# Attention of a two-layer graph kernel: scores by 64-row matmuls of two heads, and one 2048-wide clip for both tiles of both heads

## The chip, the cores and the metric

The kernel runs on all 8 cores of one Trainium2 chip. Each core takes one of the 8 graphs of the batch and computes it alone. The metric is device time in microseconds of the slowest core. The median of three runs of the kernel before is 549.26 us (548.69 to 553.57).

## The reference

Two graph layers over x (8 x 2048 nodes x 256 features) with one adjacency matrix (2048 x 2048 of 0 and 1, about 1% ones). Each layer is added to its input and normalised.

```python
# layer 0: 4 heads of 64, masked attention within chunks of 256 keys
scores = einsum('bhnd,bhjcd->bhnjc', q, kc) / sqrt(64)
scores = clip(scores, -10, 10)
scores = where(mask == 0, -10, scores)
attn = softmax(scores, axis=-1)          # over the 256 keys of one chunk
ctx = einsum('bhnjc,bhjcd->bhnd', attn, vc)   # summed over 8 chunks
x = layernorm(x + layernorm(ctx @ Wo.T + bo + x) * gamma + beta)
# layer 1: one head, e = leaky_relu(s1[n] + s2[m]), masked, softmax over all 2048 nodes
x = layernorm(x + softmax(e) @ (x @ W))
```

## The kernel before, in words

All engines are programmed by hand, each with its own list of instructions; semaphores join them. Values that need more than half precision are kept as two fp16 parts, a value and a rest, and multiplied in several passes.

**Stages.** First comes the projection of x to Q, K and V in four blocks of 512 nodes (`qk`, `v`; ScalarE's `qk_value` L559 writes the fp16 value, VectorE's `qk_rest` L760 the rest). Then first-layer attention, four blocks of 512 queries, in which the output projection, the layer norms and the transposes of one block run beside the next block. Then the second layer (`gat`), which the change leaves as it is but for names of buffers.

**One step of attention** is one head and one chunk of 256 keys (two tiles of 128 keys) for 512 queries. A block has 4 x 8 = 32 steps (`STEPS`), the four blocks 128. Keys lie on partitions, queries on columns. In a step:

- TensorE's `score` (L1161) makes two tiles of 128 x 512 scores. A head has 64 features; K1 holds the value in one half of the 128 partitions and the rest in the other, Q likewise, and K2 is K1 with its halves swapped. One matmul with K1 and one with K2 give all four products of values and rests. The swap is made by DMA (`swap_k`, L338, queue of SyncE).
- VectorE's `clip` (L786) takes max(-CLIP) and min(limit) over both tiles, 128x1024 from PSUM. `limit` is the mask as a bf16 upper bound, key tile by key tile for all 2048 queries.
- ScalarE's `exps` (L574) takes the exponential in place.
- For products in fp16, the part that bf16 cuts off a probability is made as a rest in fp16, on VectorE (`rest`, L796, the even tile of chunks 0, 3 and 6) or on GpSimd (`rest`, L426, the odd tile of six chunks). Those nine of 16 tiles (`SPLIT_TILES`) are multiplied by `pv` (L1176) in three fp16 matmuls (L1198 to L1200), the other seven in one of f32 (L1202), which the trace shows as two records.
- `pv` runs three steps after its scores (`LAG`). VectorE's `recip` (L808) and `scale` (L814) divide by the sum that stands in column 64; GpSimd's `accumulate` (L416) adds the result to `ctxs`.

PSUM has four banks for S (two steps of scores), two for O (two steps of products) and two for C (mask transposes and everything of the block before). So scores of one step can be made while the clip reads those of the step before.

**What sets the order** are lists of steps written out by hand: `pe_mix`, `dve_mix`, `pool_mix` place the output projection and the layer norms of the block before; `ADJ_STEPS` the transposes of the next block's mask; `MASK_STEPS` the conversion of the mask for the second layer; `pool_adj` the loads of the last mask block, which GpSimd issues. Every engine works strictly down its list. VectorE's is, for one step: clip, the rest of the step before, reciprocal and scaling of three steps before, then what `dve_mix` holds.

```python
for r, K in enumerate((K1, K2)):
    last = pe.matmul(S[:, s % 2, i, :], lhsT=K[:, h, m * P:(m + 1) * P], rhs=Q[:, n, h, :],
                     start=r == 0, stop=r == 1)
```

Of the kernel before, what the change touches and what calls it, by code (L numbers as in the profile page):

```python
# [34 lines left out]
def adj_resnorm_kernel(nc, x, adj, Wq, bq, Wk, bk, Wv, bv, Wo, bo, gamma, beta, W1, a1, out):  # L35
# [36 lines left out]
    with ExitStack() as ctx:  # L72
# [3 lines left out]
        def sem(name):  # L76
# [21 lines left out]
        xearly = probs[:, 0:2, :, :].rearrange("p a i c -> p (a i c)").rearrange("p (n t f) -> p n t f", n=2, t=NT)  # L98
# [5 lines left out]
        osb = sb("osb", [P, OSB, NT, DH], F32)  # L104
        rz = sb("rz", [P, 2, NT], F32)
# [9 lines left out]

        s12 = sb("s12", [P, MT, 2], F32)
# [15 lines left out]
        k1f = K1[:, :, :].rearrange("p a b -> p (a b)").bitcast(F32)  # L132
        k2f = K2[:, :, :].rearrange("p a b -> p (a b)").bitcast(F32)
        s1row = k1f[:, 0:2 * BLK].rearrange("p (i q) -> p i q", i=2)
        gprobs = [probs[:, i, :, :] for i in range(4)]
        gprobs += [k1f[:, (2 + 2 * i) * BLK:(4 + 2 * i) * BLK].rearrange("p (i c) -> p i c", i=KT) for i in range(3)]
        gprobs += [k2f[:, 4 * BLK:6 * BLK].rearrange("p (i c) -> p i c", i=KT)]
        GP = len(gprobs)
        GR = 4
        run = k2f[:, 0:BLK]  # L140
        ones = k2f[:, BLK:BLK + P]
        onesb = k2f[:, BLK + P:BLK + P + P // 2].bitcast(BF16)
        s1diag = k2f[:, 2 * BLK:3 * BLK].rearrange("p (t c) -> p t c", t=NT)
        mdiag = k2f[:, 3 * BLK:4 * BLK].bitcast(BF16).rearrange("p (i t c) -> p i t c", i=2, t=NT)


        pbf = probs[:, :, :, :].rearrange("p s i c -> p (s i c)").bitcast(BF16).rearrange(
            "p (s i c two) -> p s i c two", s=4, i=KT, two=2)[:, :, :, :, 1]
# [19 lines left out]
        O = ctx.enter_context(nc.psum_tensor("O", [P, 2, BLK], F32))  # L168
        C = ctx.enter_context(nc.psum_tensor("C", [P, 2, BLK], F32))
        Sf = S[:, :, :, :].rearrange("p a b c -> p (a b) c")  # L170
        Cb = C[:, :, :].rearrange("p a c -> p (a c)").bitcast(BF16).rearrange("p (a c) -> p a c", a=2)
        Cn = C[:, :, :].rearrange("p a c -> p (a c)").rearrange("p (t f) -> p t f", t=NT)

# [10 lines left out]
        k_swapped, v_made, v_ones = sem("k_swapped"), sem("v_made"), sem("v_ones")  # L184
# [28 lines left out]
                      q_split, k_split, v_made, x1T_split, h_read, acc_read, v_split, pv_done, k_swapped)  # L213
# [24 lines left out]
        def g_rest(eng, k, done):  # L238

            eng.wait_ge(g_exped, k + 1)  # L240
            if k >= GR:
                wait_used(eng, k - GR)
            eng.tensor_tensor(g_prest[:, k % GR, :, :], gprobs[k % GP], g_hi(k), ALU.subtract).then_inc(done, 1)  # L243
# [8 lines left out]

        def adj_stage(n, t, m):

            if n < NB - 1:
                return limit[:, t * NT + m // NT, (n + 1) * BLK + m % NT * P:(n + 1) * BLK + (m % NT + 1) * P]
            slot = small_stages[(t + m // (MT // 2) * NT) % len(small_stages)]
            return slot[:, m % (MT // 2) * P:(m % (MT // 2) + 1) * P]

# [8 lines left out]
        def rest_slot(s, i):  # L268

            return s % 4 + 4 * i  # L270

        def adds(t):
# [1126 lines left out]
```

## Time and profile before

| | us |
|---|---|
| median of 3 runs (lowest, highest) | 549.26 (548.69, 553.57) |
| the profiled execution, its own time | 547.32 |
| its span, first to last instruction of the slowest core | 545.5 |
| spans of the eight cores | 540.3 to 545.5 |
| TensorE, VectorE busy | 484.2, 451.6 |
| ScalarE, GpSimd busy | 362.2, 327.9 |

The profile gives one execution on its slowest core. PE is TensorE's matmul side (PEld its weight loads), DVE is VectorE, ACT ScalarE, POOL GpSimd, SP SyncE. L793 is line 793 of the kernel. Busy time is not idle-free work: matmul records last longer than the time to the next start, so the pace of matmuls is read from their starts. A tile's name stands without its buffer number; `K` stands for K1 and K2, `r` for r1.

### The profile page before, as it was taken

To read this page: it belongs to the slowest core of one execution; us is meant where nothing else is said; L and a number is where in the kernel's file an instruction comes from. 1 tells how busy PE (TensorE), PEld (TensorE's weight loads), DVE (VectorE), ACT (ScalarE), POOL (GpSimd) and SP (SyncE) were. 2 spreads that over 40 slices of the span, in tenths; PEclk is the share of its full clock that TensorE was granted. 3 is DMA by queue.
4 is the path that set the end of the run, shared out by engine and by line. 5 is a ranking of instruction groups with operands and counts; after the bars stand their busy time and mean duration, and the time that the engine had idled before them with its cause. 6 is when DMAs were issued, how large, how long until landed. Compare 5 with 4: busy or idle time off the path is not lost.

```text
span 545.5 us, 11939 instructions; the slowest of 8 cores (540.3 to 545.5 us)
## 1 busy us (share of the span) xinstructions
PE 484.2 (89%) x4808; PEld 371.2 (68%) x4808; DVE 451.6 (83%) x810; ACT 362.2 (66%) x449; POOL 327.9 (60%) x356
## 2 busy tenths in 40 slices
PE   4999799999999998999799999988245999999993
PEld 3556477788878876887677886776221777777773
DVE  2588899989999999999989999988888779784623
ACT  3578744885778874779576777455258686969750
POOL 0234574767887968879667879965103455545560
PEclk9999999999999999999799999999565899999998
DMA  6995991000000025004110000020000000100002
GB/s 187 136 159 120 174 154 40 2 1 2 1 3 1 3 78 78 2 2 56 24 49 32 2 1 2 1 79 1 39 0 0 2 1 1 40 0 20 22 1 77
DMA packets 19414, 21.73 MB, mean 40 GB/s; under 512 B 1440, under 2 KB 17824, under 8 KB 19360
## 3 DMA queue, kind: packets, MB, share of 16 engines
q0 software_dynamic: 7488, 8.39, 11.2%
q1 hardware_dynamic: 11872, 12.59, 8.4%
q8 instruction: 38, 0.62, 0.5%
q14 instruction: 16, 0.13, 0.1%
HBM read 23.07 MB, written 2.10 MB: 46 GB/s over the span
## 4 chain that ended last, share of the span: by engine, by line
PE 53%; DVE 26%; issue 8%; ACT 7%; DMA 4%; POOL 2%; SPq 1%; POOLq 0%; ACTq 0%; DVEq 0%
PE S L1172 10%; DVE probs L793 9%; PE O L1202 9%; PE S L1292 5%; PE S L1291 5%; PE S L1293 5%; PE S L1128 4%; DVE prest L800 3%; PE O L1269 3%; PE O L1271 3%; DVE osb L827 3%; DMA K<-K 2%; ACT Q L566 2%; ACT probs L578 2%; PE C L1128 2%
## 5 line engine op out<-in xcount | busy, mean ns | idle before, releaser
L578 ACT ACTIVATE probs<-probs,lift 128x1024 f32<-128x1024 f32 x128 | 146.6, 1147 | 92.4 <-DVE probs L793 91.3
L793 DVE SCALAR_TENSOR_TENSOR probs<-S,limit 128x1024 f32<-128x1024 f32 x128 | 155.4, 1215 | 8.2 <-PE S L1172 7.7
L430 POOL TENSOR_TENSOR prest<-probs 128x512 f16<-128x512 f32 x96 | 104.7, 1091 | 59.3 <-ACT probs L578 59.1
L1172 PE MATMUL S<-Q,K 128*128 128x512 f16 x512 | 132.1, 381 | 3.5 <-DVE probs L793 2.2
L1202 PEld LDWEIGHTS O<-V,probs 128*128 128x128 f32 x896 | 124.0, 192 | 14.8 <-POOL prest L430 4.0
L1202 PE MATMUL O<-V,probs 128*128 128x65 f32 x896 | 127.2, 276 | 1.9 <-POOL prest L430 1.1
L424 POOL TENSOR_TENSOR ctxs<-ctxs,osb 128x256 f32<-128x256 f32 x112 | 89.6, 800 | 7.7 <-DVE osb L827 5.1
L1198 PE MATMUL O<-V,probs 128*128 128x65 f16 x576 | 77.7, 194 | 6.5 <-DVE osb L827 5.3
L1199 PE MATMUL O<-V,probs 128*128 128x64 f16 x576 | 78.1, 195 | 0.0
L1200 PE MATMUL O<-V,prest 128*128 128x65 f16 x576 | 77.2, 193 | 0.0
L1198 PEld LDWEIGHTS O<-V,probs 128*128 128x128 bf16 x576 | 65.4, 117 | 14.0 <-DVE prest L800 4.4
L1293 PE MATMUL S<-V,prest 128*128 128x257 f16 x256 | 70.2, 274 | 0.0
L1172 PEld LDWEIGHTS S<-Q,K 128*128 128x128 f16 x512 | 44.7, 99 | 37.1 <-DVE probs L793 3.0
L243 POOL TENSOR_TENSOR prest<-probs 128x1024 f16<-128x1024 f32 x16 | 30.3, 1893 | 54.1 <-ACT probs L680 54.1
L1199 PEld LDWEIGHTS O<-V,probs 128*128 128x128 bf16 x576 | 54.5, 98 | 4.7
L800 DVE TENSOR_TENSOR prest<-probs 128x512 f16<-128x512 f32 x48 | 55.0, 1146 | 1.8 <-ACT probs L578 1.8
L1200 PEld LDWEIGHTS O<-V,prest 128*128 128x128 f16 x576 | 54.8, 99 | 0.0
L827 DVE TENSOR_TENSOR osb<-O,rz 128x256 f32<-128x256 f32 x112 | 47.5, 424 | 3.8
L243 POOL TENSOR_TENSOR prest<-K 128x1024 f16<-128x1024 f32 x16 | 30.3, 1893 | 26.0 <-ACT K L680 26.0
L1292 PE MATMUL S<-V,probs 128*128 128x256 f16 x128 | 35.9, 281 | 0.0
L604 ACT ACTIVATE limit<-limit,floor 128x1024 bf16<-128x1024 bf16 x32 | 35.9, 1135 | 0.0
L1291 PE MATMUL S<-V,probs 128*128 128x257 f16 x128 | 35.7, 279 | 0.0
(154 smaller groups left out, 909.7 us busy)
## 6 DMA issues: line engine op xcount, KB each, us to landing
limit<-adj POOLq DMA_DIRECT2D x12, 512.0 KB, 17.5
xin<-x SPq DMA_DIRECT2D x5, 512.0 KB, 4.5
K<-K SPq DMA_DIRECT2D x8, 256.0 KB, 6.2
Q<-x1t SPq DMA_DIRECT2D x4, 512.0 KB, 3.2
out<-x1t SPq DMA_DIRECT2D x3, 512.0 KB, 3.0
probs<-x SPq DMA_DIRECT2D x2, 512.0 KB, 12.1
Q<-adj POOLq DMA_DIRECT2D x4, 256.0 KB, 6.3
x1t<-x SPq DMA_DIRECT2D x1, 512.0 KB, 9.8
```

The costliest lines, as they stand in the source:

```text
L424: pool.tensor_tensor(dst, dst, osb[:, t % OSB, :, :], ALU.add).then_inc(summed, 1)
L430: pool.tensor_tensor(prest[:, rest_slot(s, 1), :], probs[:, s % 4, 1, :], pbf[:, s % 4, 1, :], ALU.subtract).then_inc(pool_rest_made, 1)
L578: act.activation(probs[:, s % 4, :, :], probs[:, s % 4, :, :], ACT.Exp, scale=1.0 / SC, bias=lift[:, 0:1]).then_inc(exped, 1)
L793: dve.scalar_tensor_tensor(probs[:, s % 4, :, :], S[:, s % 2, :, :], -CLIP, limit[:, j * KT:(j + 1) * KT, blk(n)], ALU.max, ALU.min).then_ ...
L800: dve.tensor_tensor(prest[:, rest_slot(s, 0), :], probs[:, s % 4, 0, :], pbf[:, s % 4, 0, :], ALU.subtract).then_inc(rest_made, 1)
L827: dve.tensor_tensor(dst, o_step(t)[0], rz[:, t % 2, :].unsqueeze(2).to_broadcast([P, NT, DH]), ALU.mult).then_inc(o_scaled, 1)
L1172: last = pe.matmul(S[:, s % 2, i, :], lhsT=K[:, h, m * P:(m + 1) * P], rhs=Q[:, n, h, :], start=r == 0, stop=r == 1)
L1198: pe.matmul(o, lhsT=hi, rhs=Vp[:, m, 0, h, :], start=i == 0, stop=False)
L1199: pe.matmul(o[:, 0:DH], lhsT=hi, rhs=Vp[:, m, 1, h, 0:DH], start=False, stop=False)
L1200: last = pe.matmul(o, lhsT=rest, rhs=Vp[:, m, 0, h, :], start=False, stop=i == KT - 1)
L1202: last = pe.matmul(o, lhsT=probs[:, s % 4, i, cols], rhs=V[:, m, h * DV:(h + 1) * DV], start=i == 0, stop=i == KT - 1)
L1293: last = pe.matmul(acc[:, 0:F + 1], lhsT=lo, rhs=Vg[:, m, 0, 0:F + 1], start=False, stop=end)
```

## The change

A step becomes a slot of two heads, one pair of key tiles and 512 queries: 16 slots a block (`SLOT`), 64 in all. In every list of steps two old steps are one slot.

- **Scores.** K and Q hold the values and rests of a pair of heads as they come from the projection: head 0 on partitions 0 to 63, head 1 on 64 to 127. `score` makes three passes (value by value, rest by value, value by rest; the product of the rests is left out), each a 64-row matmul of the one head and then of the other: 12 matmuls a slot for 8 before. K2 and the DMA swap go, and `qk_value` and `qk_rest` write 128 partitions in two instructions where four wrote 64.
- **Clip.** One of 128x2048 a slot. It reads all four banks of S, so a slot's scores wait for the clip of the slot before (`clipped, t // 2`).
- **Probabilities.** Six buffers of 128x1024 (`SLOTS`), each a key tile of both heads. Rests are made tile by tile for both heads: tiles 7 and 15 on VectorE, ten tiles on GpSimd; four of 16 tiles stay whole (seven before).
- **Products.** `LAG` is two slots. Products of a slot's two heads go to two of three PSUM banks (R), whose middle bank is the second one of every slot; reciprocal, scaling and accumulation take both heads at once (128x512). One bank is left for transposes, mask and projection (D), so these come in halves.
- **Mask.** `limit` is stored block by block, so that one block's two key tiles are contiguous.
- **Order.** VectorE does reciprocal and scaling of slot p-3 ahead of the clip of slot p, with part of the layer norm in between. `mix_T(n, 0)` moves to slot 12 of its own block. The loads of the last mask block are spread over slots 12 of block 1 and 0, 3, 4, 8 and 9 of block 2.

```diff
-    DVE_REST = (0, 3, 6)
-    POOL_REST = (0, 1, 3, 4, 6, 7)
-    SPLIT_TILES = sorted([KT * j for j in DVE_REST] + [KT * j + 1 for j in POOL_REST])
-    OSB = 3
-    LAG = 3
+    DVE_REST = (7, 15)
+    POOL_REST = (0, 2, 3, 4, 6, 8, 10, 11, 12, 14)
+    SPLIT_TILES = sorted(DVE_REST + POOL_REST)
+    OSB = 2
+    LAG = 2
+    SLOTS = 6
...
+        limit = sb("limit", [P, NB, MT, BLK], BF16)
+        Q = sb("Q", [P, NB, 2 * FT, BLK], F16)
+        K = sb("K", [P, 2, FT, N], F16)
+        probs = sb("probs", [P, SLOTS // 2, 2, KT, BLK], F32)
+        prest = sb("prest", [P, SLOTS, 2, BLK], F16)
...
+        R = ctx.enter_context(nc.psum_tensor("R", [P, 4, BLK], F32))
+        O, C = R[:, 0:2, :], R[:, 2:4, :]
+        D = C[:, 1, :]
...
+        def unit(a, t):
+            return a[:, t // 2 % (SLOTS // 2), :, t % 2, :]
...
+        def tile(t):
+            return t % MT
+        def sub_head(v):
+            return (v + v // 2) % 2
+        def bank(v):
+            return ((0, 1), (2, 1))[v // 2 % 2][v % 2]
...
-        ADJ_STEPS = (15, 16, 17, 18, 22, 23, 24, 25)
+        ADJ = (1, 2, 7, 8, 9, 10, 11, 13)
...
-                swap_k(0)
-                swap_k(1)
...
+            def accumulate(p):
+                g = p // CH % 2
+                dst = ctxs[:, :, g * P:(g + 1) * P]
+                if p % CH > 0:
+                    pool.wait_ge(o_scaled, p + 1)
+                    pool.wait_ge(summed, adds(p) + AHEAD)
+                    pool.tensor_tensor(dst, dst, osb[:, p % OSB, :, :], ALU.add).then_inc(summed, 1)
+            def rest(t):
+                if tile(t) in POOL_REST:
+                    pool.wait_ge(exped, t + 1)
+                    pool.tensor_tensor(prest[:, t % SLOTS, :, :], unit(probs, t), unit(pbf, t),
+                                       ALU.subtract).then_inc(pool_rest_made, 1)
...
-                    for r in range(2):
-                        rr = slice(64 * r, 64 * r + 64)
-                        dst = Q[rr, n, 2 * o + r, :] if w == 0 else K1[rr, 2 * o + r, blk(n)]
-                        last = act.activation(dst, Sf[rr, 2 * w + o, :], ACT.Identity, bias=bqk[rr, w, o:o + 1])
+                    last = act.activation(qk_part(n, w, 0, o), Sf[:, 2 * w + o, :], ACT.Identity, bias=bqk[:, w, o:o + 1])
...
+                dve.wait_ge(scored, t + 2)
...
+                lim = limit[:, n, tile(t):tile(t) + 2, :].rearrange("p m c -> p (m c)").unsqueeze(1).to_broadcast([P, 2, 2 * BLK])
+                dve.scalar_tensor_tensor(probs[:, t // 2 % (SLOTS // 2), :, :, :].rearrange("p e i c -> p e (i c)"),
+                                         S[:, :, :, :].rearrange("p e i c -> p e (i c)"), -CLIP, lim,
+                                         ALU.max, ALU.min).then_inc(clipped, 1)
...
+                    if p > LAG:
+                        recip(p - LAG - 1)
+                        scale(p - LAG - 1)
...
+                    clip(n, 2 * u)
+                    if p > 0:
+                        rest(2 * p - 1)
...
+                if not no_wait:
+                    pe.wait_ge(clipped, t // 2)
+                passes = ((0, 0), (1, 0), (0, 1))
+                for kk, qk in passes:
+                    for e in range(2):
+                        rows_e = slice(e * DH, (e + 1) * DH)
+                        last = pe.matmul(S[:, e, t % 2, :], lhsT=K[rows_e, kk, o, m * P:(m + 1) * P],
+                                         rhs=Q[rows_e, n, qk * FT + o, :],
+                                         start=(kk, qk) == passes[0], stop=(kk, qk) == passes[-1])
...
+                if x == 0:
+                    pe.wait_ge(exped, made)
+                    pe.wait_ge(rest_made, rests(made - 1, DVE_REST))
+                    pe.wait_ge(pool_rest_made, rests(made - 1, POOL_REST))
+                if v > 2:
+                    pe.wait_ge(o_scaled, v // 2 - 1 + x)
...
+            pe_mix = {3: lambda n: mix_T(n, 1), 5: lambda n: [mix_project(n, t) for t in (0, 1)],
+                      6: lambda n: [mix_project(n, t) for t in (2, 3)],
+                      14: lambda n: x1T(n, 0), 15: lambda n: x1T(n, 1)}
```

How the instructions stand is printed below; a line number is that of the kernel it is taken from. TensorE before, in a block after the first: scores of a step (S from Q and K), products of whole tiles (O), a piece of the output projection (C), and the next scores.

```order
L1172 MATMUL S<-Q,K 128x512 x4
L1202 MATMUL O<-V,probs 128x65 x8
L1128 MATMUL C<-WTh,cTh 128x256 x2
L1128 MATMUL C<-WTl,cTh 128x256 x2
L1128 MATMUL C<-WTh,cTl 128x256 x2
L1172 MATMUL S<-Q,K 128x512 x4
```

And after, in the first block: a whole tile's product, a mask transpose, the twelve score matmuls of a slot, and the first split product (value, value, rest).

```order
L1248 MATMUL R<-V,probs 128x65
L1163 MATMUL R<-identb,limit 128x128 x8
L1216 MATMUL S<-Q,K 128x512 x12
L1244 MATMUL R<-V,probs 128x65
L1245 MATMUL R<-V,probs 128x64
L1246 MATMUL R<-V,prest 128x65
```

Four score matmuls in a row have become twelve, with the products of two heads between them.

VectorE, a step with a rest in it, before:

```order
L793 SCALAR_TENSOR_TENSOR probs<-S,limit 128x1024
L800 TENSOR_TENSOR prest<-probs 128x512
L812 RECIPROCAL rz<-O 128x4
L827 TENSOR_TENSOR osb<-O,rz 128x256
L793 SCALAR_TENSOR_TENSOR probs<-S,limit 128x1024
```

And a slot with a rest in it, after:

```order
L821 SCALAR_TENSOR_TENSOR probs<-S,limit 128x2048
L829 TENSOR_TENSOR prest<-probs 128x1024
L836 RECIPROCAL rz<-R 128x8
L851 TENSOR_TENSOR osb<-R,rz 128x2x4x64
L821 SCALAR_TENSOR_TENSOR probs<-S,limit 128x2048
```

The sequence is the same with twice the columns; the rest stands in one slot of four.

GpSimd in block 2, where it also issues loads of the mask (DMA), before; prest is a rest, ctxs the accumulation, r the layer norm:

```order
L430 TENSOR_TENSOR prest<-probs 128x512
L424 TENSOR_TENSOR ctxs<-ctxs,osb 128x4x64
L287 TENSOR_TENSOR r<-r,rows 128x512
L403 DMA WTl<-adj 128x1024
L430 TENSOR_TENSOR prest<-probs 128x512
```

And after:

```order
L451 TENSOR_TENSOR prest<-probs 128x1024
L445 TENSOR_TENSOR ctxs<-ctxs,osb 128x4x128
L321 TENSOR_TENSOR r<-r,rows 128x512
L425 DMA Q<-adj 128x1024
L451 TENSOR_TENSOR prest<-probs 128x1024 x2
```

The rests and the accumulations have twice the columns, and two rests stand in a row behind the DMA.

## Rows read from the trace of the kernel before

**Rows 1.** Busy us of each engine (instructions), TensorE clock, DMA, in attention

```profile
58.70:367.70 309.00, 294.72 (x3453) 234.83 (x3450) 292.23 (x511) 212.88 (x212) 236.70 (x257) 0.99 0.17 33
```

**Rows 2.** Groups by line in attention: shapes, count | busy us, mean ns | idle before

```profile
L793 DVE SCALAR_TENSOR_TENSOR probs<-S,limit 128x1024 f32<-128x1024 f32 x128 | 155.4, 1215 | 8.2 <-PE S L1172 7.7
L578 ACT ACTIVATE probs<-probs,lift 128x1024 f32<-128x1024 f32 x128 | 146.6, 1147 | 92.4 <-DVE probs L793 91.3
...
L430 POOL TENSOR_TENSOR prest<-probs 128x512 f16<-128x512 f32 x96 | 104.7, 1091 | 59.3 <-ACT probs L578 59.1
L424 POOL TENSOR_TENSOR ctxs<-ctxs,osb 128x256 f32<-128x256 f32 x111 | 88.9, 801 | 7.0 <-DVE osb L827 4.4
...
L800 DVE TENSOR_TENSOR prest<-probs 128x512 f16<-128x512 f32 x48 | 55.0, 1146 | 1.8 <-ACT probs L578 1.8
...
L827 DVE TENSOR_TENSOR osb<-O,rz 128x256 f32<-128x256 f32 x111 | 47.1, 424 | 3.8
...
L812 DVE RECIPROCAL rz<-O 128x4 f32<-128x4 f32 x127 | 21.9, 173 | 1.3 <-PE O L1202 1.2
...
L293 POOL TENSOR_TENSOR r<-r,xin 128x512 f32<-128x512 f32 x6 | 7.7, 1276 | 0.0
...
L414 POOL TENSOR_TENSOR rs<-rs,mhalf 128x4 f32<-128x4 f32 x6 | 6.2, 1041 | 0.5
```

**Rows 3.** Timeline, TensorE and VectorE, first scores: start us, us, instruction [idle before]

```profile
58.71 1.89 PE L1172 MATMUL S<-Q,K 128*128 128x512 f16 x8
...
59.77 2.35 DVE L793 SCALAR_TENSOR_TENSOR probs<-S,limit 128x1024 f32<-128x1024 f32 x2 [0.72 <-PE S L1172]
...
61.14 2.08 PE L1172 MATMUL S<-Q,K 128*128 128x512 f16 x8 [0.55 <-DVE probs L793]
```

**Rows 4.** Timeline, TensorE, two steps of the first block, first products and next scores

```profile
73.37 0.33 PE L1202 MATMUL O<-V,probs 128*128 128x65 f32 x2
...
74.65 1.03 PE L1172 MATMUL S<-Q,K 128*128 128x512 f16 x4
...
78.11 0.19 PE L1198 MATMUL O<-V,probs 128*128 128x65 f16 x1
...
78.83 1.03 PE L1172 MATMUL S<-Q,K 128*128 128x512 f16 x4
```

**Rows 5.** Page, costliest groups: GpSimd's rest of the second layer

```profile
L243 POOL TENSOR_TENSOR prest<-probs 128x1024 f16<-128x1024 f32 x16 | 30.3, 1893 | 54.1 <-ACT probs L680 54.1
```

**Rows 6.** Timelines of VectorE and GpSimd around three of VectorE's rests

```profile
129.43 1.04 POOL L430 TENSOR_TENSOR prest<-probs 128x512 f16<-128x512 f32 x1 [1.71 <-ACT probs L578]
129.77 1.25 DVE L800 TENSOR_TENSOR prest<-probs 128x512 f16<-128x512 f32 x1
...
179.00 0.69 DVE L800 TENSOR_TENSOR prest<-probs 128x512 f16<-128x512 f32 x1 [0.95 <-ACT probs L578]
179.04 1.54 POOL L430 TENSOR_TENSOR prest<-probs 128x512 f16<-128x512 f32 x1
...
257.18 4.72 DVE L800 TENSOR_TENSOR prest<-probs 128x512 f16<-128x512 f32 x1 [0.88 <-ACT probs L578]
257.47 0.59 POOL L403 DMA_DIRECT2D Q<-adj  x1
```

**Rows 7.** Timeline of the projection, three engines

```profile
17.49 2.77 ACT L566 ACTIVATE Q<-S,bqk 64x512 f16<-64x512 f32 x4 [3.28 <-PE S L1128]
...
24.78 0.59 PE L1128 MATMUL S<-xTh,WTh 128*128 128x512 f16 x2 [1.31 <-DVE xTl L758]
...
44.71 1.07 PE L1120 MATMUL C<-identb,limit 128*128 128x128 bf16 x16 [1.11 <-DVE xTl L758]
...
53.22 2.76 ACT L566 ACTIVATE K<-S,bqk 64x512 f16<-64x512 f32 x4
...
54.31 1.06 PE L1120 MATMUL C<-identb,limit 128*128 128x128 bf16 x16
...
56.00 4.13 ACT L555 ACTIVATE limit<-C,floor 128x1024 bf16<-128x1024 bf16 x4
```

More of the change, by code:

```diff
@@ L266, in n_whole, with pair_banks, adds, rests @@
             return [t for t in range(NT) if n * NT + t not in SPLIT_TILES]
-        def rest_slot(s, i):
-            return s % 4 + 4 * i
-        def adds(t):
-            return t // CH * (CH - 1) + max(t % CH - 1, 0)
-        def rests(t, chunks):
-            return t // CH * len(chunks) + sum(j <= t % CH for j in chunks)
+        def tile(t):
[4 more added lines that the diff above has]
+            return ((0, 1), (2, 1))[v // 2 % 2][v % 2]
+        def pair_banks(p):
+            return R[:, p % 2:p % 2 + 2, :]
+        def adds(p):
+            return p // CH * (CH - 1) + max(p % CH - 1, 0)
+        def rests(t, tiles):
+            return sum(tile(x) in tiles for x in range(t + 1))
         def bcast(i):
@@ L713, in _ @@
             normalise(1, NB - 1, 0, x1t)
-            x1T_value(NB - 1)
+            for h in range(2):
+                x1T_value(NB - 1, h)
             read_h(NB - 1)
@@ new lines, in attend @@
+            def attend(n, first):
+                for u in range(SLOT):
+                    p = n * SLOT + u
+                    if p > LAG:
+                        recip(p - LAG - 1)
+                        scale(p - LAG - 1)
+                    if n > 1 and u == 0:
+                        x1T_rest(n - 2, 1)
+                    if not first and u in dve_mix_pre:
+                        dve_mix_pre[u](n - 1)
+                    clip(n, 2 * u)
+                    if p > 0:
+                        rest(2 * p - 1)
+                    if first and u == 0:
+                        v_value_in(NB - 1)
+                    if first and u in dve_w1:
+                        dve_w1[u]()
+                    if not first and u in dve_mix_post:
+                        dve_mix_post[u](n - 1)
+                    if u == 13:
+                        mix_rest(n, 0)
@@ L1079, in _ @@
                 run_max(0, m)
-            x1T_rest(NB - 1)
+            for h in range(2):
+                x1T_rest(NB - 1, h)
             for m in range(7, early):
@@ L1159, in v, with score @@
                 last.then_inc(v_psum, 1)
-            def score(n, s, head=False):
+            def score(n, s, no_wait=False):
                 t = n * STEPS + s
-                h, j = s // CH, s % CH
-                if isinstance(n, int) and h == 0 and j * KT % NT == 0:
-                    pe.wait_ge(k_swapped, (j * KT // NT + 1) * 32 + AHEAD)
-                if not head:
-                    pe.wait_ge(clipped, t - 1)
-                for i in range(KT):
-                    m = j * KT + i
-                    for r, K in enumerate((K1, K2)):
-                        last = pe.matmul(S[:, s % 2, i, :], lhsT=K[:, h, m * P:(m + 1) * P], rhs=Q[:, n, h, :],
-                                         start=r == 0, stop=r == 1)
-                last.then_inc(scored, 1)
@@ L1238, in attend @@
             def attend(n, first):
-                for s in range(STEPS):
-                    if first and s == 1:
+                adj = FIRST_ADJ if first else ADJ
+                for u in range(SLOT):
+                    p = n * SLOT + u
+                    if first and u == 0:
                         pe.wait_ge(k_split, NB + AHEAD)
-                    score(n, s, head=first and s < 2)
-                    if first and s == LAG:
+                    score(n, 2 * u, no_wait=p == 0)
+                    score(n, 2 * u + 1, no_wait=p == 0)
+                    if first and u == LAG:
@@ L1259, in shift @@
+                    if not first and u in pe_mix:
+                        pe_mix[u](n - 1)
+                    if n < NB - 1 and u in adj:
+                        transpose_adj(n + 1, adj.index(u))
+                    if u == 12:
+                        mix_T(n, 0)
             def shift(k):
```

466 lines of the change are left out of this document (222 added, 244 removed).

## The prediction

> **What bounds the kernel now.** The span was first cut into stretches. First-layer attention runs from the first score matmul to the end of the last product of probabilities and values, 309.0 us of the 545.5; there TensorE is busy 294.7, VectorE 292.2, GpSimd 236.7 and ScalarE 212.9 us at a granted clock of 0.99 [rows 1]. The reader is to see two engines near 95% at once, so a change has to relieve both, and GpSimd with a fifth in reserve. The groups by line of that stretch come next: what VectorE does there is mostly 128 clips of 1215 ns, 48 rests of 1146 ns and 128 pairs of reciprocal and scaling, and GpSimd's is 96 rests and 112 additions [rows 2]. The timeline then gives the pace of single matmuls and the ways from one engine to the next [rows 3, 4].
>
> **GpSimd, the engine that gets more.** Its rests become 80 of 128x1024 instead of 96 of 128x512. A rest of that size stands in the second layer at 1893 ns [rows 5]: 80 x 1.893 = 151.4 us. Its additions become 56 of 128x512; the nearest row of that size, two f32 sources, is L293 with 1276 ns: 71.5 us. The 24 additions and multiplications of the layer norm for three blocks stay (24 x 1.276 = 30.6 us), so do six powers (6 x 1.041 = 6.2 us) [rows 2] and eight DMA issues of the last mask block at 0.59 [rows 6], 4.7 us. To this come VectorE's 16 rests of 128x1024. GpSimd and VectorE don't run a rest at the same time: a VectorE rest that starts first takes 0.69 us and GpSimd's beside it 1.54, one that starts behind a GpSimd rest takes 1.25 [rows 6]. A double one alone is 0.69 + 512 columns at VectorE's pace of about 1 ns, 1.2 us, and 16 x 1.2 = 19 us of GpSimd's time go to them. Sum: 284 us, against 237 busy before. A block with layer-norm work has 20 x 1.893 + 14 x 1.276 + 8 x 1.276 + 2 x 1.041 + 4 x 1.2 = 72.9 us, the first block without it 60.6.
>
> **The cycle of scores and clips.** The scores now fill all four PSUM banks of S in one slot (two tiles, two heads), so score, clip and next score stand in a row. The clip of 2048 is 1.215 + 1024 columns more at 1.04 (1.215 less some 0.15 of overhead) = 2.28 us. From the end of a clip to the matmul that waited for it I read 60.98 (59.77 + 1.215) to 61.14, 0.16 us; from the first of four score matmuls to the clip 58.71 to 59.77, 1.06 us, with 0.213 between matmuls (eight records in 1.89 us, the last one lasting 0.38) [rows 3]. Twelve 64-row matmuls are not in this trace. Their bounds are six times 0.213 (two heads side by side, disjoint partitions and banks) and twelve times; I take six, since the nearest row is that of a 512-column score matmul and the second head shares no row of the array and no bank with it. Then score to clip is 1.06 + 2 x 0.213 = 1.48, and a slot 2.28 + 0.16 + 1.48 = 3.92 us.
> In every other slot the products hold a tile that isn't split. Eight mixed tile products take 73.37 to 74.65, 1.28 us, eight split ones 78.11 to 78.83, 0.72 us [rows 4]; two heads are 2.56 and 1.44. So a mixed slot is TensorE's too: 1.28 + 2.56 = 3.84, plus between nothing and 0.34 for the two turns between 64 and 128 rows (twice the 0.17 by which a score matmul outlasts its start-to-start time); that is 3.92 (the cycle) to 4.18, and I take the middle, 4.05. In one slot of four VectorE has its rest in the way: 2.2 + 1.6 (1.2 alone, and some 0.4 of waiting for GpSimd) + 0.82 for reciprocal and scaling (0.17 + 0.42 [rows 2], 256 columns more and gaps) = 4.6 to 5.0, taken as 4.8. These are half of the mixed slots. Eight slots: 4 x 3.92 + 2 x 4.05 + 2 x 4.8 = 33.4 us; a block of 16 slots 66.8. What else TensorE does in a mixed slot without a rest is not hidden: two mask transposes (8 x 128 columns at 0.42 ns, 0.43 each), one projection (12 x 256, 1.28) and four transposes (some 0.5), 2.7 us a block, so 69.5.
> The Trainium skill (TensorEngine Tiling (Array Packing), Key Properties) says that tiles work independently of each other, and that changing the tiling mode drains the engine; no run here shows either yet. By the second the 16 mixed slots without a rest would stand at 4.18, 16 x 0.13 = 2.1 us more than in my sum.
>
> **The sum of the stage.** In blocks 1 to 3 GpSimd's 72.9 stands above the cycle's 69.5. Its surplus lies in slots 8 to 13, where the layer norm stands between rests that TensorE needs two slots later, so it becomes a wait of TensorE and, through the layer-norm statistics ahead of the clip, of VectorE. I put 1.5 us on top for stretches where GpSimd waits for an exponential: 74.4, and 3.5 more in block 2 for six of the DMA issues. Stage, the first block at 70 by the cycle: 70 + 74.4 + 77.9 + 74.4 = 296.7, and behind the last clip two exponentials (1.147 each [rows 2]), a rest (1.893) and a split pair (1.44), 5.6: 302.3 us against 309.0, so -6.7 us.
>
> **The start.** Each of Q's and K's values takes four ScalarE instructions of 64x512 now, 2.77 us [rows 7], and as many on VectorE; two of 128x512 have the same columns each, so half. TensorE waits three times for the split of x behind them, 1.31 us the first time and 1.11 the last [rows 7]; these waits, 3.6 us, go, since value and remainder of Q are then 1.4 + 1.5 us earlier. In the last block the mask conversions start when K's value is done (53.22 + 2.76, 56.00) and release the first score. K's value then starts at 53.22 - 3.6 - 1.4 = 48.2 and ends at 49.6, and the conversion waits instead for its transposes behind V, 54.31 - 3.6 + 0.45 + 0.2 = 51.4 [rows 7]. So the first score moves by 56.0 - 51.4, from 58.71 to 54.1: -4.6 us. For K's swaps by DMA TensorE waits only inside the stage, once and for under 1 us; I take nothing for them. The mask block's contiguous store changes no instruction's column count: nothing. Behind attention the order changes little, and the second layer keeps its instructions and buffers: nothing.
>
> **Total:** -6.7 - 4.6 = -11.3 us. The profiled execution took 547.32, 1.9 below the median of 549.26; so 536 for such an execution and 538 us for the median.
>
> **Rivals.**
> 1. GpSimd keeps ahead, and the cycle sets the end: 4 x 69.5 + 5.6 = 283.6, -25.4 and -4.6: 519 us. For it: GpSimd idled 72 us of the stage, and slots 0 to 7 have room to work ahead. Against it: its sum is above 280, and three slots of buffer are all there are.
> 2. VectorE's rest waits for GpSimd longer than I took. It stands ahead of reciprocal, scaling and the next clip, and TensorE's next scores wait for that clip. If each waits for a whole rest of GpSimd, 1.9 instead of 0.4, rest slots are 6.3, and 16 x 1.5 = 24 us come in, some 6 to 17 of them not under GpSimd's surplus: 544 to 555, say 548. One rest now took 4.72 us, from 257.18, across a DMA issue of GpSimd and the instructions after it [rows 6], and the change puts such issues into slots next to VectorE's rests. The Trainium skill (SBUF — State Buffer, Who interferes with whom) says that issue order decides who blocks, for one whole instruction; by that no rest would wait over 1.9 us, but the row of 4.72 says otherwise, and the measurement decides.
> 3. The change doesn't do what it says: the two heads' matmuls run one after the other. Score to clip is then 1.48 + 1.28 = 2.76, a slot 5.20, a mixed one 2.56 + 2.56 and the turns, 5.2 to 5.5: eight slots 42.2, the stage 338 + 11 + 5.6 = 354, +45 and -4.6: about 590 us. It decides from the point where a pair takes over 1.35 times a single matmul: slots of 4.64 and not 4.2 make up the 309 of before and the start's 4.6. For it: no row shows two matmuls at once; 24 split products in 0.72 us are 30 ns each, just their 65 columns. Against it: the operands share nothing.
>
> **How the numbers follow.** Forecast 0.46, with a range of its own of 531 to 543; rival 1 0.20 (513 to 530); rival 2 0.24, up to 556; rival 3 0.10. About 1% (5.5 us) is what a measurement of this kernel can tell from no change. Faster by over 1%: rival 1 and nearly all of the forecast, 0.64; within 1%: most of rival 2, 0.21; slower: rival 3 and the top of rival 2, 0.15. The range of 516 to 556 leaves out rival 3 and thin ends.
>
> **What would show it.** Right: two score matmuls with starts a few ns apart and twelve of them in about 1.3 us; clips of 2.28; GpSimd busy over 90% of attention; a first score near 54; TensorE or VectorE waiting for GpSimd in slots 8 to 13 of blocks 1 to 3. Wrong: score matmuls 0.21 us apart without overlap; VectorE rests of 3 us and more; GpSimd with idle time while slots run at 4.2 us.

## The result: slower by 3.4%

The changed kernel takes 569.15 us (median of 5 runs, 567.02 to 585.40), the kernel before 549.26 (547.75 to 553.57). The ratio is 1.0342, with a 95% interval of 1.0301 to 1.0383. Ratios, here and below, are taken over the runs in the faster of the chip's two states, for the changed kernel three of the five. I had forecast 538 us with a range of 516 to 556: wrong in sign and outside the range. The profiled execution took 567.42 us with a span of 565.6.

The span is cut as before. The first score stands at 51.32 instead of 58.71 [rows 3]: 7.4 us gained. Attention ends at 386.65 and lasts 335.3 instead of 309.0 us: 26.3 lost. What follows takes 179.0 instead of 177.8. Together +20.1 us, the difference of the spans (565.6 and 545.5). So the whole loss lies in the stage that was to gain 6.7.

Busy us of each engine (instructions) and TensorE's granted clock in attention, which answers to [rows 1]:

```profile
51.32:386.65 335.33, 286.89 (x3903) 208.37 (x3902) 265.65 (x290) 209.35 (x216) 269.66 (x185) 0.90 0.14 27
```

No engine is near 95% any more: TensorE is busy 286.9, VectorE 265.7, GpSimd 269.7 of 335.3. And the clock is 0.90 instead of 0.99. I cut the stage into pieces of 4 us and took busy time times (1 - granted clock) in each, which is what the slow clock added: 29.2 us, against 3.0 before. TensorE's work at full clock thus fell by 34.0 us, from 291.7 (294.7 - 3.0) to 257.7 (286.9 - 29.2). Of that, 26.2 came back as slow matmuls, and its idle time rose by 34.1, from 14.3 to 48.4. These two are what has to be explained. Where the idle time lies, TensorE's waits in the stage say (us in all, times, longest; "issue" is a wait without a named releaser):

```profile
PE S L1216 <- DVE probs L821: 23.5, 29, 2.5
...
PE R L1244 <- DVE osb L851: 11.5, 7, 4.3
PE R L1244 <- issue: 7.3, 2, 3.7
...
PE R L1163 <- DVE cTl L876: 5.5, 2, 3.0
...
PE R L1244 <- POOL prest L451: 0.6, 1, 0.6
```

They add up to 48.4, the whole of it: 23.5 us for the clip, 11.5 for VectorE's scaling (osb), 5.5 for its remainder (cTl). The 7.3 are two waits, whose matmuls start at 233.08 and 276.23, 0.1 us behind the ends of VectorE's two longest rests. So TensorE waits for VectorE, and directly for GpSimd only 0.6 us.

Groups by line in the stage, which answer to [rows 2]: shapes, count | busy us, mean ns | idle before.

```profile
L451 POOL TENSOR_TENSOR prest<-probs 128x1024 f16<-128x1024 f32 x80 | 151.5, 1902 | 55.7 <-ACT probs L600 55.5
L821 DVE SCALAR_TENSOR_TENSOR probs<-S,limit 128x2048 f32<-128x2048 f32 x64 | 146.4, 2287 | 38.0 <-PE S L1216 37.4
...
L1244 PE MATMUL R<-V,probs 128*128 128x65 f16 x768 | 107.7, 201 | 19.5 <-DVE osb L851 11.5 <-issue 7.3 <-POOL prest L451 0.6
...
L1216 PE MATMUL S<-Q,K 64*128 64x512 f16 x768 | 104.9, 411 | 23.5 <-DVE probs L821 23.5
...
L445 POOL TENSOR_TENSOR ctxs<-ctxs,osb 128x512 f32<-128x512 f32 x55 | 69.9, 1270 | 13.1 <-DVE osb L851 13.1
...
L829 DVE TENSOR_TENSOR prest<-probs 128x1024 f16<-128x1024 f32 x16 | 34.3, 2144 | 2.3 <-ACT probs L600 2.3
```

The durations are as forecast: clip 2287 ns (2.28), GpSimd's rest 1902 (1.893), addition 1270 (1.276). The waits are not. The clip waits for scores (37.4 us), the scores for the clip (23.5), GpSimd's rest for ScalarE's exponential (55.5). Every engine waits for the next in a ring. Only VectorE's rests are off: 2144 ns against 1.6 us.

The timeline of the first two scores answers to [rows 3]:

```profile
51.32 1.47 PE L1216 MATMUL S<-Q,K 64*128 64x512 f16 x12
...
52.83 2.29 DVE L821 SCALAR_TENSOR_TENSOR probs<-S,limit 128x2048 f32<-128x2048 f32 x1 [4.67 <-PE S L1216]
...
55.18 1.47 PE L1216 MATMUL S<-Q,K 64*128 64x512 f16 x12 [2.39 <-DVE probs L821]
```

Twelve 64-row matmuls take 1.47 us, so the two heads do run side by side, and score, clip, score is 3.86 us (forecast 3.92). The starts of the 64 clips give the pace. Block 0 lasts 71.1 us, blocks 1 and 2 84.7 and 88.0, and block 3 76.6 up to its last clip. Unloaded slots are 3.86 in every block. The lost time sits in slots 4 to 15 of the later blocks, where single slots last 5 to 11 us. The longest is slot 12 of block 2, which answers to [rows 6] (timelines of VectorE and of GpSimd):

```profile
269.60 6.52 DVE L829 TENSOR_TENSOR prest<-probs 128x1024 f16<-128x1024 f32 x1
...
278.61 2.26 DVE L821 SCALAR_TENSOR_TENSOR probs<-S,limit 128x2048 f32<-128x2048 f32 x1
```

```profile
268.85 1.88 POOL L451 TENSOR_TENSOR prest<-probs 128x1024 f16<-128x1024 f32 x1
270.70 1.27 POOL L445 TENSOR_TENSOR ctxs<-ctxs,osb 128x512 f32<-128x512 f32 x1
271.94 1.25 POOL L327 TENSOR_TENSOR r<-r,xin 128x512 f32<-128x512 f32 x1
273.16 1.88 POOL L451 TENSOR_TENSOR prest<-probs 128x1024 f16<-128x1024 f32 x1
```

VectorE's rest begins at 269.60 and ends at 276.12. It gets through only when GpSimd, which starts three more instructions meanwhile, falls idle at 275.04; the 1.1 us from there are its work. The next clip comes at 278.61, 11.2 us after the one before.

A second place is slot 13: TensorE's mask transposes wait for VectorE's remainder (L876, the fp16 rest of the transposed context), which stands behind the clip. The timeline of TensorE, and stretches of 4 us (TensorE's clock is the third figure from the right):

```profile
190.46 1.01 PE L1163 MATMUL R<-identb,limit 128*128 128x128 bf16 x8 [3.04 <-DVE cTl L876]
191.40 2.74 PE L1216 MATMUL S<-Q,K 64*128 64x512 f16 x12
```

```profile
184.00:188.00 4.00, 3.42 (x63) 2.13 (x61) 3.93 (x12) 2.07 (x3) 3.98 (x4) 1.00 0.10 9
188.00:192.00 4.00, 1.54 (x12) 1.06 (x14) 3.38 (x5) 2.25 (x3) 3.92 (x5) 0.71 0.96 121
192.00:196.00 4.00, 4.00 (x28) 2.39 (x23) 3.41 (x2) 3.01 (x5) 4.00 (x3) 0.50 0.04 7
196.00:200.00 4.00, 4.00 (x30) 3.88 (x30) 0.97 (x3) 2.19 (x2) 2.54 (x2) 0.50 0.76 243
200.00:204.00 4.00, 4.00 (x44) 1.86 (x43) 2.09 (x3) 0.60 (x1) 1.26 (x1) 0.58 0.05 19
```

TensorE idles 3.04 us, the granted clock goes to 0.50 (1.2 GHz) although TensorE is then busy 4.00 of 4.00 us, and twelve score matmuls take 2.74 instead of 1.47.

### The profile page after: what moved, and what is told of

It reads as the page before. It is cut to its first block, busy times and chain, and to the rows that moved or that the text cites. A ratio compares the mean times of both kernels' runs of the same rounds, so it can differ in the third digit from the quotient of the medians.

```text
span 565.6 us, 12393 instructions; the slowest of 8 cores (557.6 to 565.6 us)
## 1 busy us (share of the span) xinstructions
PE 474.3 (84%) x5256; PEld 344.1 (61%) x5256; DVE 411.3 (73%) x574; ACT 346.2 (61%) x437; POOL 361.6 (64%) x293
## 4 chain that ended last, share of the span: by engine, by line
PE 47%; DVE 24%; POOL 12%; issue 10%; ACT 3%; DMA 2%; SPq 1%; POOLq 0%; ACTq 0%; DVEq 0%
DVE probs L821 14%; PE S L1216 10%; POOL prest L451 6%; PE S L1352 5%; PE S L1351 5%; PE S L1353 5%; PE R L1248 5%; PE S L1171 5%; POOL ctxs L445 3%; PE R L1329 3%; PE R L1331 3%; ACT probs L600 2%; PE R L1171 2%; DMA x1t<-x 2%; DVE osb L851 2%
## 5 line engine op out<-in xcount | busy, mean ns | idle before, releaser
L451 POOL TENSOR_TENSOR prest<-probs 128x1024 f16<-128x1024 f32 x80 | 151.5, 1902 | 55.7 <-ACT probs L600 55.5
L821 DVE SCALAR_TENSOR_TENSOR probs<-S,limit 128x2048 f32<-128x2048 f32 x64 | 146.4, 2287 | 38.0 <-PE S L1216 37.4
L1216 PE MATMUL S<-Q,K 64*128 64x512 f16 x768 | 104.9, 411 | 23.5 <-DVE probs L821 23.5
L1244 PE MATMUL R<-V,probs 128*128 128x65 f16 x768 | 107.7, 201 | 19.5 <-DVE osb L851 11.5
L1244 PEld LDWEIGHTS R<-V,probs 128*128 128x128 bf16 x768 | 89.2, 120 | 51.1 <-issue 19.6
L1245 PE MATMUL R<-V,probs 128*128 128x64 f16 x768 | 107.2, 201 | 0.0
L1246 PE MATMUL R<-V,prest 128*128 128x65 f16 x768 | 106.0, 198 | 0.0
L1248 PE MATMUL R<-V,probs 128*128 128x65 f32 x512 | 98.9, 306 | 0.0
L245 POOL TENSOR_TENSOR prest<-probs 128x1024 f16<-128x1024 f32 x24 | 45.4, 1893 | 65.4 <-ACT probs L711 65.4
L1248 PEld LDWEIGHTS R<-V,probs 128*128 128x128 f32 x512 | 84.0, 206 | 0.0
L445 POOL TENSOR_TENSOR ctxs<-ctxs,osb 128x512 f32<-128x512 f32 x56 | 71.1, 1270 | 14.5 <-DVE osb L851 14.5
L1216 PEld LDWEIGHTS S<-Q,K 64*128 64x128 f16 x768 | 34.4, 99 | 69.2 <-DVE probs L821 25.4
L1246 PEld LDWEIGHTS R<-V,prest 128*128 128x128 f16 x768 | 76.4, 103 | 0.0
L1245 PEld LDWEIGHTS R<-V,probs 128*128 128x128 bf16 x768 | 76.2, 103 | 0.0
L1048 DVE TENSOR_TENSOR probs<-probs,R 128x1024 f32<-128x1024 f32 x24 | 29.2, 1217 | 21.8 <-PE R L1331 21.8
```

The costliest lines, as they stand in the source:

```text
L445: pool.tensor_tensor(dst, dst, osb[:, p % OSB, :, :], ALU.add).then_inc(summed, 1)
L451: pool.tensor_tensor(prest[:, t % SLOTS, :, :], unit(probs, t), unit(pbf, t), ALU.subtract).then_inc(pool_rest_made, 1)
L821: dve.scalar_tensor_tensor(probs[:, t // 2 % (SLOTS // 2), :, :, :].rearrange("p e i c -> p e (i c)"), S[:, :, :, :].rearrange("p e i c -> ...
L1216: last = pe.matmul(S[:, e, t % 2, :], lhsT=K[rows_e, kk, o, m * P:(m + 1) * P], rhs=Q[rows_e, n, qk * FT + o, :], start=(kk, qk) == passes ...
L1244: pe.matmul(o, lhsT=hi, rhs=Vp[:, m, 0, h, :], start=i == 0, stop=False)
L1245: pe.matmul(o[:, 0:DH], lhsT=hi, rhs=Vp[:, m, 1, h, 0:DH], start=False, stop=False)
```

## Experiments

Four theories were separated. **Cycle:** one clip that reads all four banks leaves no score ahead, so each delay of VectorE stops TensorE. **Exclusion:** VectorE's rests and shifts (a shift is a 128x4 instruction of the layer norm) are held while GpSimd works. **Clock:** the half clock behind TensorE's waits costs more than the waits. **Load:** GpSimd's sum of work sets the pace, as the prediction had it. Ratios are to the kernel before, run beside each edit on the same chip (1% is 5.5 us); the changed kernel stands at 1.0342.

**Two clips.** The clip is cut back into one for each tile:

```diff
-dve.wait_ge(scored, t + 2)      # one 128x2048 clip, S[:, e, t % 2, :]
+dve.wait_ge(scored, t + 1)      # two of 128x1024, S[:, t % 2, e, :]
...
-pe.wait_ge(clipped, t // 2)
+pe.wait_ge(clipped, t - 1)
```

> The 2048-wide clip is split again, into one of 128x1024 for each tile (both heads), the four banks of S are numbered by tile and then head, and the scores of a tile wait only for the clip two tiles earlier; nothing else is undone. Cycle theory (the clip that reads all four banks, with the scores behind it, is the loss): slots without other work fall from 3.86 to about 3.3 us, and 64 slots give about -25, 540 to 548 us. Exclusion theory (VectorE's rests and shifts are held while GpSimd works, and the waits that follow are the loss): such slots may gain, but the slots of 5 to 11 us in the last three blocks stay; 555 to 565 us, and rests of over 4 us are still there.

Measured: 1.0059 (1.0022 to 1.0097), 553.51 us: 2.8 points, 15.6 us, come back. The size is between the two theories, and both are in it: rests of 6.73 and 6.78 us are still there, with slots of 10 and 12 us. In two the clips cost VectorE more, 150.8 us for 146.4, so what comes back is the double buffer and not time of the instruction. That is a large part of the loss, and it isn't all.

**VectorE's rests left out.** The rest calls and the wait for them go:

```diff
-if p > 0:
-    rest(2 * p - 1)             # VectorE
...
-pe.wait_ge(rest_made, rests(made - 1, DVE_REST))
```

> VectorE's 16 rests are left out: the products of these tiles read what an earlier tile left in the slot, with all matmuls as before. Exclusion theory: the two rests of 5.57 and 6.52 us go with the TensorE waits of 3.6 us behind them, and 14 rests of 1.2 to 2.0 us go from slots in which they stand ahead of reciprocal, scaling and the next clip; -9 for the long ones, -8 to -12 for the others and 3 to 6 for slow matmuls behind the waits, 545 to 552 us. Cycle theory: rests lie beside TensorE's work; only the long ones count, 558 to 565 us.

Measured: 0.9987 (0.9947 to 1.0027): 19.5 us less, in exclusion's range. But a rest costs in two ways, by its own time ahead of the next clip and by its wait. That was told apart next.

**Rests of four columns.**

```diff
-dve.tensor_tensor(prest[:, t % SLOTS, :, :], unit(probs, t), unit(pbf, t), ...
+dve.tensor_tensor(prest[:, t % SLOTS, :, 0:2], unit(probs, t)[:, :, 0:2], unit(pbf, t)[:, :, 0:2], ...
```

> VectorE's 16 rests work on 2 of 512 columns of each head; the other columns of those rests keep what an earlier tile left. Theory that the wait for GpSimd is the cost: such a rest still lasts up to 5 us where GpSimd works through, and the time stays above 558 us, though 16 us of VectorE's work are gone. Theory that the work of the rests is the cost: the same time as with the rests left out, 546 to 552 us.

Measured: 1.0104 (1.0066 to 1.0141), 555.21 us, between the two. Of the 19.5 us, 6.4 (1.0104 - 0.9987, give or take 3) are waits that stay when the work is gone, and 13.1 go with the work, most of it for its place in VectorE's order: GpSimd's own instructions became only some 4 us shorter in all. The wait by itself, VectorE then GpSimd:

```profile
261.57 5.46 DVE L830 TENSOR_TENSOR prest<-probs 128x4 f16<-128x4 f32 x1
```

```profile
260.82 1.88 POOL L451 TENSOR_TENSOR prest<-probs 128x1024 f16<-128x1024 f32 x1
262.67 1.27 POOL L445 TENSOR_TENSOR ctxs<-ctxs,osb 128x512 f32<-128x512 f32 x1
263.91 1.25 POOL L327 TENSOR_TENSOR r<-r,xin 128x512 f32<-128x512 f32 x1
265.13 1.88 POOL L451 TENSOR_TENSOR prest<-probs 128x1024 f16<-128x1024 f32 x1
```

Four columns take 5.46 us, to 267.03; GpSimd falls idle at 267.01. In the other 15 places the same instruction takes 0.15 to 1.00.

**VectorE's rests to GpSimd.**

```diff
-DVE_REST = (7, 15)
+DVE_REST = ()
-POOL_REST = (0, 2, 3, 4, 6, 8, 10, 11, 12, 14)
+POOL_REST = (0, 2, 3, 4, 6, 7, 8, 10, 11, 12, 14, 15)
```

> VectorE's 16 rests move to GpSimd, which then has 96 of 128x1024; nothing else changes. Load theory: GpSimd's sum grows by 16 x 1.9 less the 16 x 1.2 us in which VectorE held it, and the time with it: 570 to 582 us. Exclusion theory: VectorE has no rest that can be held, which gave 18 us when the rests were left out, and GpSimd has idle time for most of 30 us more: 550 to 562 us.

Measured: 1.0406 (1.0342 to 1.0469), 574.10 us, the load theory's range, but with an interval that reaches to the changed kernel's. About 30 us more of GpSimd's work and no held rest: the 19.5 us that the rests cost are eaten up, and against the kernel with the rests left out 23 us are lost (1.0406 to 0.9987). So GpSimd had no 30 us to give away, though it idles 65 us of the stage. Its idle time lies in other slots than its work: in the changed kernel it is busy 19.1 us of the 20 from 120 to 140, and 11.5 of those from 280 to 300.

**Less work for GpSimd.** Its additions and multiplications of the layer norm take 8 columns, so the result is incomplete (one of four places shown):

```diff
+w = F if g == NB - 1 else 8
-eng.tensor_tensor(r1[:, half(h), :], r1[:, half(h), :], bcast(2), ALU.mult)
+eng.tensor_tensor(r1[:, half(h), 0:w], r1[:, half(h), 0:w], bcast(2)[:, :, 0:w], ALU.mult)
```

> GpSimd's 24 additions and multiplications of the layer norm inside attention work on 8 of 256 columns; the rest of that computation is left out, everything else is as in the changed kernel. Load theory (GpSimd's sum of work sets the pace of the last three blocks): 24 x 1.1 us less, -20 to -30 us, 540 to 548 us. Exclusion theory: fewer rests are held, but the ones that stand behind a rest of GpSimd stay; -8 to -15 us, 553 to 560 us. If GpSimd's load doesn't matter: 564 to 570 us.

Measured: 1.0169 (1.0118 to 1.0220), 558.67 us: 9.5 us for some 23 of work (34.4 us of these instructions became 11.2), exclusion's range. The longest of VectorE's rests is now 1.98 us instead of 6.52. So the load counts, but not as a sum that sets the pace; that it counts where it stands back to back beside VectorE's rests fits this and isn't shown by itself.

**Filler matmuls.** At eight places where TensorE waits, matmuls that nobody reads:

```diff
+FILL_PRE = {(0, 1): 22, (2, 5): 33, (2, 13): 33}
+FILL_MID = {(1, 9): 21, (3, 9): 21}
+FILL_END = {(1, 13): 27, (2, 13): 20, (3, 13): 20}
```

> Matmuls whose result nobody reads stand where TensorE waited over 2.2 us (eight places, 20 to 33 of 248 columns each, about 0.1 us apiece, in an unused part of a products' bank); no other wait is changed. Clock theory (the granted clock falls to half behind such a wait and costs more than the wait itself): the half-clock stretches behind these places go, about 3 us for each of eight places, 542 to 552 us with a mean granted clock above 0.94. Rival (the waits themselves are the loss, and the slow matmuls lie beside other waits): 564 to 572 us.

Measured: 1.0201 (1.0115 to 1.0287), median 564.16 us; by the ratio a gain of 7.7 us, to some 560, between the two ranges, and the two kernels' intervals only just miss each other. The clock rose to between 0.930 and 0.959 over the cores (before the edit 0.903 to 0.923), and what the slow clock adds in the stage of the profiled core fell from 29.2 to 11.1 us. So the clock is a cause of its own, for no wait was removed; but of 18 us of slow matmuls only some 8 were on the path.

**Two single waits.** One edit moves the remainder of slot 13 ahead of the clip, the other moves the layer norm's shift to GpSimd:

```diff
+if u == 13:
+    mix_rest(n, 0)
 clip(n, 2 * u)
```

> One instruction moves on VectorE: in slot 13 the remainder of the transposed context is taken ahead of the clip, not behind it. Theory of the single bank (TensorE's mask transposes, and in block 3 the next scores, wait 2.4 to 3.0 us in slot 13 for that remainder, and the half-clock stretch that follows comes from this wait): the wait shrinks to under 1 us and the granted clock stays at 1.0 behind it, -2.2 and some 4 us of slow matmuls in each of three blocks, 548 to 556 us. Rival (the wait is slack, another one takes its place): 564 to 569 us.

Measured: 569.21 us, median of 4 runs from 562.46 to 573.66; no ratio can be given, so the time is inconclusive. The trace does show the step: the transposes wait 0.83 instead of 3.04 us, and the scores behind them take 1.47. But those scores now wait 1.50 us for the clip, so part of the wait has moved.

```diff
+pool.tensor_scalar(nmr[:, :], mv[:, :, 0], -1.0, None, ALU.mult)
...
+pool.tensor_tensor(nmr[:, :], nmr[:, :], rs[:, 1, :], ALU.mult).then_inc(ln_shift[kind], 1)
...
-14: lambda g: shifts(1, g),     # and 8: shifts(0, g), VectorE
```

> The shift of the layer norm (128x4) moves from VectorE to GpSimd, behind the power that it needs, in the six places inside attention; GpSimd gets two short instructions for each, VectorE no longer waits for GpSimd's power. Exclusion theory: slots 8 fall from 7.5 to about 5 us, and slot 14 by some 2 us where the shift took 1.82 to 1.86 us for four columns; with the half clock behind it -10 to -15 us, 553 to 559 us. Rival (products and rests of GpSimd are late anyway, so the wait moves on): 564 to 570 us.

Measured: 1.0339 (1.0295 to 1.0384): no gain. In block 1 slot 8 fell from 7.53 to 4.45 us, as expected, and the time came back in slot 12, which rose from 6.39 to 8.20: VectorE waits there 0.90 us for GpSimd's addition (L328), its rest takes 2.52 us instead of 1.69, and TensorE waits in slot 13 for 4.03 us:

```profile
189.49 1.01 PE L1171 MATMUL R<-identb,limit 128*128 128x128 bf16 x8 [4.03 <-DVE cTl L884]
190.43 2.74 PE L1224 MATMUL S<-Q,K 64*128 64x512 f16 x12
```

**These two and the two clips together.**

> Two clips of 1024, the shift on GpSimd, and the remainder of the transposed context ahead of the clips of slot 13, together; VectorE's rests stay. If the losses are separate places they add: some -8 for the clips, -12 for the shift and -5 for the remainder, 540 to 548 us. If one place stands behind another (GpSimd's surplus or the held rests bound these stretches): 550 to 558 us.

Measured: 0.9995 (0.9966 to 1.0023). To the two clips' 1.0059 the other two add 3.5 us, not 17, and the two intervals touch. With 549 us by the ratio it lies above the range for losses that add, and just under the other. Rests of 6.89 and 7.39 us still stand in block 2.

**Unsplit tiles instead of VectorE's rests, alone and with the three edits.** Tiles 7 and 15 go through the products whole, so the result stays complete:

```diff
-DVE_REST = (7, 15)
+DVE_REST = ()                   # POOL_REST as in the change
```

> The changed kernel with one edit: tiles 7 and 15 go unsplit, VectorE has no rests. Exclusion theory: against the kernel with the rests left out (0.9987 of before) TensorE gets 16 slots longer by some 0.7 us, 11 us: 556 to 562 us. If TensorE's added work lies beside the wide clips: 547 to 552 us.

Measured: 1.0153 (1.0100 to 1.0205), 559.58 us: 10.4 us gained on the changed kernel, and 9.1 lost on the one with the rests left out, which are TensorE's added products.

> The three edits (two clips, shift on GpSimd, remainder ahead of the clips of slot 13) and VectorE's rests dropped for good: tiles 7 and 15 go through the products unsplit, so TensorE has 32 more whole tile products of 0.64 us more each, some 18 us, and VectorE never touches a rest. Exclusion theory: the rests held 6.9 and 7.4 us, the clock falls behind them and 14 rests of 1.2 to 2.4 us go, which is worth more than the 18 us, part of which lies beside the clips: 528 to 540 us, faster than both kernels. Rival (TensorE's work now bounds the odd slots too): 546 to 556 us.

Measured: 0.9746 (0.9711 to 0.9781), 534.58 us: faster than both kernels. Busy time in the same 200 us of four kernels (before, changed, this one, and the next):

```profile
100.00:300.00 200.00, 193.12 (x2285) 155.82 (x2284) 188.60 (x328) 144.52 (x145) 155.06 (x169) 0.98 0.11 23
```

```profile
100.00:300.00 200.00, 171.13 (x2384) 123.97 (x2385) 162.28 (x175) 132.73 (x139) 165.64 (x115) 0.92 0.12 23
```

```profile
100.00:300.00 200.00, 196.73 (x2670) 148.57 (x2666) 159.61 (x227) 156.62 (x158) 187.85 (x139) 1.00 0.11 23
```

```profile
100.00:300.00 200.00, 188.43 (x2542) 141.99 (x2539) 148.56 (x173) 142.34 (x148) 176.06 (x131) 0.98 0.11 23
```

TensorE is busy 196.7 of 200 us at a clock of 1.00; in the changed kernel 171.1 at 0.92. VectorE has 40 us to spare, and of its delays less reaches TensorE (scores wait 6.3 us for clips in the stage, see below, for 23.5 in the changed kernel). GpSimd is now near its limit too, busy 187.9 of 200.

**The wide clip put back into it.** The first experiment's diff, reversed:

> The fastest version so far (0.9746 of before) with one part of the change put back: the 2048-wide clip, with the scores of both tiles behind it. Theory that the single-buffered cycle costs something of its own, also where nothing else is late: 16 us and more are lost again (two clips took 16 us off the changed kernel), 549 to 560 us, with TensorE's idle in each slot and half-clock stretches. Rival (once VectorE's rests and waits are gone, TensorE's products bound the slots and the cycle hides behind them): 534 to 541 us.

Measured: 1.0051 (1.0017 to 1.0085), 552.70 us: 16.7 us lost, as the cycle theory said. TensorE's waits for the clip come back. Waits of this kernel and, below, of the one with two clips (us in total, times, longest); in each pair the clip's wait for scores comes first, then that of the scores for the clip:

```profile
DVE probs L829 <- PE S L1224: 44.7, 52, 4.7
...
PE S L1224 <- DVE probs L829: 17.5, 20, 2.5
```

```profile
DVE probs L829 <- PE S L1224: 9.7, 22, 4.0
...
PE S L1224 <- DVE probs L829: 6.3, 14, 1.7
```

## Why the prediction was wrong, step by step

**Start: right mechanism, mis-sized.** Forecast 4.6, measured 7.4 us. The first score waited for the mask conversions behind V's transposes, as said. But these stand at 47.87 instead of 54.31 [rows 7], 6.4 us earlier and not 3.6; what went from the projection beside the three waits wasn't tried.

**Single durations: right.** Clip, rest, addition, score to clip (1.51 for 1.48) and slot (3.86 for 3.92) came out within some 2%. Rival 3 (the heads one behind the other) is refuted by twelve matmuls in 1.47 us; that is the rule of the Trainium skill (TensorEngine Tiling (Array Packing), Key Properties) that tiles work independently, and the trace agrees. Its other half, the drain on a change of tiling mode, put mixed slots at 4.18; unhindered they are 4.24, as near as that. It isn't shown apart: the scores of such a slot take 1.41 us (304.07 to 305.48) and the products 2.83 (to 308.31) for my 1.28 and 2.56, and of this excess of 0.40 some 0.18 is the pace of the products themselves. The rest, 0.22, lies at the two turns and fits a drain.

**GpSimd's sum: right size, mostly another way to TensorE.** It was to set blocks 1 to 3 at 74.4 to 77.9 us, with TensorE waiting for rests in slots 8 to 13. Of such waits there are 0.6 us. GpSimd is busy 269.7 of 335.3 us, for a forecast of 265 without the 19 us that it was to lose to VectorE's rests; its rests at 1902 ns and its additions at 1270 show no such loss. It counts all the same. In the profile's chain of work that ended last it has 12% of the span, for 2% before:

```profile
PE 53%; DVE 26%; issue 8%; ACT 7%; DMA 4%; POOL 2%; SPq 1%; POOLq 0%; ACTq 0%; DVEq 0%
```

```profile
PE 47%; DVE 24%; POOL 12%; issue 10%; ACT 3%; DMA 2%; SPq 1%; POOLq 0%; ACTq 0%; DVEq 0%
```

In block 1 this chain runs mainly through GpSimd from 132 to 165 us, up to the power for which VectorE's shift waits, as the prediction had said of the layer-norm statistics. But 23 us less of GpSimd's work gave 9.5, and 30 us more cost 23: it counts, and its sum doesn't set the pace.

**The step that failed: the 1.5 us on top.** I took each block as the larger of two sums of mean slots, GpSimd's 72.9 and the cycle's 69.5, and put 1.5 us on it, for GpSimd's waits for an exponential. Other waits between the engines, but for 0.4 us in each of VectorE's rests, and a fall of the clock I put at nothing. The three later blocks took 84.7, 88.0 and, with a last slot of about 4, some 81: 27 us above the 226.7 forecast. The tail behind the last clip took 11.1 instead of 5.6. The first block, which has no layer norm, came at 71.1 for 70, in part by luck: its slot 2 ran at a clock of 0.50 behind a wait of 2.48 us and took 7.96, 3.7 more than an unhindered mixed slot. What the runs showed in place of the 1.5:
- With all four banks behind one clip no score lies ahead, so a wait of VectorE is a wait of TensorE at once. Two clips gave 15.6 us on the changed kernel, and the wide one cost 16.7 in the best version. I had the cycle's length right and missed that it takes away the slack that made mean slots a fair sum.
- VectorE's rests stand in that ring: 19.5 us, of which some 6.4 are waits for GpSimd.
- TensorE's clock fell from 0.99 to 0.90. Its new idle time was followed by stretches at half clock; filling eight waits gave 7.7 us.

These don't add: they are stops of one ring, and e.g. the shift moved to GpSimd freed one place and filled the next.

**Rival 2: right mechanism, wrong price.** Its range ended at 555. VectorE's rests do wait, but not for a whole rest of GpSimd each: 14 of 16 last up to 1.98 us and two 5.57 and 6.52. Against the rule of the Trainium skill (SBUF — State Buffer, Who interferes with whom) that issue order decides, for one whole instruction, both long rests and the one of four columns outlast instructions that GpSimd starts after them; there the row of 4.72 [rows 6] was the better guide, and I had given it too little weight. Elsewhere the traces go with the rule: a rest of four columns at 346.54 ends at 347.17 with the one GpSimd addition beside it (347.15), though GpSimd's next instruction follows at once.

**What stays open.** Whether the remainder ahead of the clip pays by itself wasn't settled. Why VectorE is held past GpSimd's next instructions in a few places and not in most isn't known. The lag of two slots and the three shared banks for products weren't tried alone, though TensorE waits 11.5 us for the scaling that frees those banks. The mask stored by blocks wasn't tried alone; the clip's 2287 ns, as worked out from the old layout, says that it costs nothing there. Why the granted clock fell behind some waits and not behind others of like length stays open.

## What to carry to other kernels

Merging instructions to save their overhead may merge their waits too: before a buffer becomes single, ask which engine's delays it was hiding, and don't add up mean slots once it is gone. An operation of VectorE that GpSimd can hold doesn't belong in a ring that feeds TensorE without slack; here paying for it in TensorE's own work (unsplit products, 9.1 us on the path) was cheaper than the 19.5 us of the rests. When a wait is removed, look in the next slots for where it went before counting the gain.

## What the hardware showed that I had not expected

- A VectorE subtraction of four columns, both sources in SBUF, took 0.15 us at its shortest and 5.46 in one place beside four GpSimd instructions that followed each other without a gap; there it ended when GpSimd fell idle. In most places it was through with the one GpSimd instruction beside it, in 0.40 to 1.00 us. The changed kernel's 128x4 shift took 0.16 to 1.86 us; the long ones ended with the GpSimd rest beside them. The clips, which read PSUM, stayed at 2.26 to 2.29 us.
- The granted clock went to 0.50 behind some idle stretches of TensorE and stayed there while TensorE was busy all the time (192 to 200 above); behind the wait of 3.04 us it was below 1.00 up to about 204.
- The cores spread more: spans of 557.6 to 565.6 us, against 540.3 to 545.5 before, with the same program on each.
